# Layer number loaded first, weights issued from ScalarE's queue, ternary matrices prepared one after the other, last sums in early and late parts on TensorE

## The diff under test

At the start: SyncE's queue reads the first layer number before any load and issues the small adapter weights, while ScalarE's queue issues the first sequence's x, then w1T, the convolution's weights and w2T. gamma and beta get a semaphore of their own (s_n0), waited for by the norm and not by the first matmul. w1T and w2T each get their own sum, mean, rounding and clip; the first two rounds of every engine's loop are written out in a new order, with w2T's part behind the second sequence's first work. The second sequence's adapter uses p_c instead of p_a. At the end: planes 2 and 3 are read two sequences at a time, the tiles that hold the planes change places (planes 2 and 3 now in `rows`), TensorE adds x and planes 0 and 1 for all three of its sequences before it waits for planes 2 and 3, and SyncE's queue stores VectorE's five sequences.

```diff
@@ -205,10 +205,11 @@
         home = sb("home", [P, YR], I32)
         assert len(yr) == YR
         rows_f = rows[:].rearrange("p t k d -> p (t k d)")
-        planes = [[rows_f[:, (k * NB + b) * LAST:(k * NB + b + 1) * LAST] for b in range(NB)] for k in range(2)]
-        planes.append([flat(a[:]).bitcast(F32)[:, h * LAST:(h + 1) * LAST] for a in (ternary1, ternary2, q2T) for h in range(2)]
-                      + [halves[n][:] for n in ("ga0", "be0")])
-        planes.append([halves[n][:] for n in ("bup", "wup", "ga1", "be1", "wdn", "deq_bc")] + [flat(a[:]) for a in (xf, xfT)])
+        planes = [
+            [flat(a[:]).bitcast(F32)[:, h * LAST:(h + 1) * LAST] for a in (ternary1, ternary2, q2T) for h in range(2)]
+            + [halves[n][:] for n in ("ga0", "be0")],
+            [halves[n][:] for n in ("bup", "wup", "ga1", "be1", "wdn", "deq_bc")] + [flat(a[:]) for a in (xf, xfT)],
+            *([rows_f[:, (k * NB + b) * LAST:(k * NB + b + 1) * LAST] for b in range(NB)] for k in range(2))]
         PE_SUMS = (NB - 3, NB - 2, NB - 1)
 
 
...
@@ -313,6 +316,17 @@
 
         w1f = zb[:, :, :].rearrange("p a b -> p (a b)")
         w2f = sbuf_s[1][:, :, :].rearrange("p a b -> p (a b)")
+
+        def load_x(eng, b):
+            n = b % 2
+            eng.dma_start(xTb[n][:], xT[:, b * S:(b + 1) * S].rearrange("(k p) t -> p k t", p=P)).then_inc(s_x[n], 16)
+            eng.dma_start(xs[:, TB * b:TB * b + TB, :], x[b].rearrange("(j p) d -> p j d", p=P)).then_inc(s_x[n], 16)
+
+        def store(eng, b):
+            eng.dma_start(out[b].rearrange("(j p) d -> p j d", p=P), xs[:, TB * b:TB * b + TB, :]).then_inc(s_out, 16)
+
+        def p_ad(b):
+            return p_c if b == 1 else p_a
 
         block = ctx.enter_context(nc.Block())
 
@@ -324,15 +338,15 @@
                 if b >= 2:
                     sp.wait_ge(s_ya, b - 1)
                     sp.wait_ge(s_q1, b - 1)
-                sp.dma_start(xTb[n][:], xT[:, b * S:(b + 1) * S].rearrange("(k p) t -> p k t", p=P)).then_inc(s_x[n], 16)
-                sp.dma_start(xs[:, TB * b:TB * b + TB, :], x[b].rearrange("(j p) d -> p j d", p=P)).then_inc(s_x[n], 16)
                 r = sp.value_load(id0[0:1, b:b + 1], min_val=0, max_val=l0_w1.shape[0] - 1)
+                if b:
+                    load_x(sp, b)
                 one = bass.ds(r, 1)
                 sp.dma_start(w1b[n][:], l0_w1[one].rearrange("a (k p) n -> p (a k) n", p=P)).then_inc(s_p0[n], 16)
+                sp.dma_start(b1b[n][:], l0_b1[one].rearrange("a n -> n a")).then_inc(s_p0[n], 16)
                 sp.dma_start(w2b[n][:], l0_w2b2[one].rearrange("a k n -> (a k) n")).then_inc(s_p0[n], 16)
-                sp.dma_start(b1b[n][:], l0_b1[one].rearrange("a n -> n a")).then_inc(s_p0[n], 16)
-                sp.dma_start(ga0[n][:], l0_gamma[one].rearrange("a n -> (a n)").partition_broadcast(P)).then_inc(s_p0[n], 16)
-                sp.dma_start(be0[n][:], l0_beta[one].rearrange("a n -> (a n)").partition_broadcast(P)).then_inc(s_p0[n], 32)
+                sp.dma_start(ga0[n][:], l0_gamma[one].rearrange("a n -> (a n)").partition_broadcast(P)).then_inc(s_n0[n], 16)
+                sp.dma_start(be0[n][:], l0_beta[one].rearrange("a n -> (a n)").partition_broadcast(P)).then_inc(s_n0[n], 16)
 
             def load_layer1(b):
                 n = b % 2
@@ -350,10 +364,6 @@
                 sp.dma_start(be1[n][:], l1_beta[one].rearrange("a n -> (a n)").partition_broadcast(P)).then_inc(s_p1[n], 16)
 
             load_layer0(0)
-            sp.dma_start(zb[:, :, :].rearrange("p a b -> p (a b)"),
-                         w1T.rearrange("(k p) f -> p k f", p=P)).then_inc(s_w1, 16)
-            sp.dma_start(convs[:], conv).then_inc(s_conv_w, 16)
-            sp.dma_start(sbuf_s[1][:], w2T.rearrange("(c p) d -> p c d", p=P)).then_inc(s_w2, 16)
             sp.dma_start(router[:], routerT.rearrange("(k p) e -> p k e", p=P)).then_inc(s_small, 16)
             sp.dma_start(rbias[:], router_bias.partition_broadcast(P)).then_inc(s_small, 16)
             load_layer0(1)
@@ -404,10 +414,20 @@
             for k in range(TOP_K):
                 for u, count in enumerate(counts[k]):
                     sp.wait_ge(s_back[u], count)
-                for b in range(NB):
-                    sp.dma_start(planes[k][b].rearrange("p (j d) -> p j d", j=TB),
-                                 done[k * TOK + b * S:k * TOK + (b + 1) * S, :].rearrange("(j p) d -> p j d", p=P)
-                                 ).then_inc(s_planes[k // 2][b], 16)
+                if k < 2:
+                    for b in range(NB):
+                        sp.dma_start(planes[k][b].rearrange("p (j d) -> p j d", j=TB),
+                                     done[k * TOK + b * S:k * TOK + (b + 1) * S, :].rearrange("(j p) d -> p j d", p=P)
+                                     ).then_inc(s_planes[0][b], 16)
+                else:
+                    for b in range(0, NB, 2):
+                        sp.dma_start(rows_f[:, ((k - 2) * NB + b) * LAST:((k - 2) * NB + b + 2) * LAST].rearrange(
+                            "p (j d) -> p j d", j=2 * TB),
+                            done[k * TOK + b * S:k * TOK + (b + 2) * S, :].rearrange("(j p) d -> p j d", p=P)
+                        ).then_inc(s_planes[1][b // 2], 16)
+            for n, b in enumerate(b for b in range(NB) if b not in PE_SUMS):
+                sp.wait_ge(s_sum, n + 1)
+                store(sp, b)
             for n in range(TILES - BACK, TILES):
                 wait_back(sp, n)
             sp.wait_ge(s_out, 16 * NB)
@@ -530,19 +550,19 @@
             pe.wait_ge(s_const, N_CONST)
             pe.wait_ge(s_ident, 2)
 
-            def weight_sums():
-                pe.wait_ge(s_wsum, 2)
-                pe.matmul(p_pair[0][:, 0:2], ones[:], wstat[:], start=True, stop=True).then_inc(s_wtot, 1)
+            def weight_sum(n):
+                pe.wait_ge(s_wsum, n + 1)
+                pe.matmul(p_tok[:, n * 512:n * 512 + 1], ones[:], wstat[:, n:n + 1], start=True, stop=True).then_inc(s_wtot, 1)
 
             p_tok_use = {"sequence": None, "places": 0}
 
             def adapter0_hidden(b):
                 pe.wait_ge(s_x[b % 2], 32 * seq(b))
                 pe.wait_ge(s_p0[b % 2], N_P0 * seq(b))
-                if b:
-                    pe.wait_ge(s_deq, b)
+                if b >= 2:
+                    pe.wait_ge(s_deq, 1 if b == 2 else b)
                 for k in range(DK):
-                    ins = pe.matmul(p_a[0:A0, 0:S], w1b[b % 2][:, k, :], xTb[b % 2][:, k, :],
+                    ins = pe.matmul(p_ad(b)[0:A0, 0:S], w1b[b % 2][:, k, :], xTb[b % 2][:, k, :],
                                     start=k == 0, stop=k == DK - 1)
                 ins.then_inc(s_hT, 1)
 
@@ -550,8 +570,8 @@
 
                 pe.wait_ge(s_hr, b + 1)
                 for j in range(TB):
-                    pe.matmul(p_a[:, j * D:(j + 1) * D], ident[:], xs[:, TB * b + j, :], start=True, stop=False)
-                    ins = pe.matmul(p_a[:, j * D:(j + 1) * D], hT[:, j * P:(j + 1) * P], w2b[b % 2][:],
+                    pe.matmul(p_ad(b)[:, j * D:(j + 1) * D], ident[:], xs[:, TB * b + j, :], start=True, stop=False)
+                    ins = pe.matmul(p_ad(b)[:, j * D:(j + 1) * D], hT[:, j * P:(j + 1) * P], w2b[b % 2][:],
                                     start=False, stop=True)
                 ins.then_inc(s_ya, 1)
 
...
@@ -597,6 +617,8 @@
 
             def hidden_by_token(b, j):
                 pe.wait_ge(s_silu, NP * (b + 1))
+                if b == 0:
+                    pe.wait_ge(s_wscale, 2)
                 if b:
                     pe.wait_ge(s_x1, TB * (b - 1) + j + 1)
                 if j == 0:
@@ -626,6 +648,8 @@
                 pe.wait_ge(s_x1, TB * (b + 1))
                 if b:
                     pe.wait_ge(s_lg, b)
+                else:
+                    pe.wait_ge(s_deq, 2)
                 for k in range(DK):
                     for j in range(TB):
                         ins = pe.transpose(p_c[:, k * S + j * P:k * S + (j + 1) * P],
@@ -692,10 +716,24 @@
                                         start=t == 0, stop=t == hi - 1)
                 ins.then_inc(s_pre, 1)
 
-            for i in range(NB + 4):
+            adapter0_hidden(0)
+            weight_sum(0)
+            adapter0_out(0)
+            adapter0_hidden(1)
+            adapter0_out(1)
+            adapter0_quant(0)
+            token_scales(0)
+            weight_sum(1)
+            up_pair(0, 0)
+            up_pair(0, 1)
+            adapter0_quant(1)
+            token_scales(1)
+            up_pair(0, 2)
+            adapter0_hidden(2)
+            up_pair(0, 3)
+            up_pair(1, 0)
+            for i in range(3, NB + 4):
                 run(adapter0_out, i - 1)
-                if i == 1:
-                    weight_sums()
                 run(ffn_out, i - 4, 0)
                 run(quant_by_channel, i - 4, 1)
                 run(conv_pair, i - 3, 3)
@@ -796,13 +834,19 @@
```

(127 more changed lines are left out.)

## What the kernel has to compute

```python
# first half
h = relu(x @ W1[id0] + b1[id0]);  a = x + h @ W2[id0] + b2[id0]
z = layernorm(a) * gamma[id0] + beta[id0]
h = bit_linear(z, w1)               # rows rounded to 8 bits, w1 to -1, 0, 1 by its mean magnitude
h = silu(depthwise_conv1d(h, conv_w, conv_b))     # three taps along the tokens, 1024 channels
x = x + bit_linear(h, w2)
# second half
z = relu(x @ down_w[id1] + down_b[id1]);  y = x + z @ up_w[id1] + up_b[id1]
xf = layernorm(y) * ln_g[id1] + ln_b[id1]
combine = route(xf)                 # 16 experts in 4 groups, 4 experts for each token
out = sum over e of combine[:, e:e+1] * (silu(xf @ w_gate[e].T) * (xf @ w_up[e].T)) @ w_down[e].T
x = x + out

def weight_quant(w):
    scale = 1.0 / clip(mean(abs(w)), 1e-5)
    return clip(round(w * scale), -1, 1) / scale
```

## Baseline

| | us |
|---|---|
| time, median of 3 runs (lowest to highest) | 392.94 (392.75 to 394.05) |
| the profiled execution: its time, its span | 393.72, 391.9 |
| PE busy | 321.1 (82%) |
| DVE busy | 275.3 (70%) |
| ACT busy | 202.5 (52%) |
| POOL busy | 178.8 (46%) |
| first matmul of the first sequence (from the span's start) | 12.65 |
| first reduction of w1T, of w2T | 15.14, 18.37 |
| first dequantization (L1085) | 37.63 |
| first term of the last sums on PE, last store issued | 367.29, 389.26 |

### One profiled run, no edit

How to read it: one execution, slowest core, us unless ns; L and a number is a source line. 1 busy time by engine, 2 the same in 40 slices (tenths; PEclk the granted TensorE clock), 3 DMA queues, 4 the chain that set the end, 5 groups by cost and what they waited for, 6 DMA issues and landing times.

```text
span 391.9 us, 7203 instructions
## 1 busy us (share of the span) xinstructions
PE 321.1 (82%) x1791; PEld 252.9 (65%) x1791; DVE 275.3 (70%) x911; ACT 202.5 (52%) x403; POOL 178.8 (46%) x223
## 2 busy tenths in 40 slices
PE   0517498999999796897496588999999999999766
PEld 0314276787878584686385366878888888888332
DVE  0371859999999999989956846783455555555880
ACT  1073638767888872799327346555444444434001
POOL 3410000221212104868477527777777777766500
PEclk9999579999999898999869578999999999999969
DMA  3922523653758301526162184797865543897962
GB/s 85 298 77 73 109 87 91 221 170 104 231 149 197 71 0 37 126 91 140 42 151 94 67 224 156 214 232 229 269 188 151 171 146 110 253 297 287 318 219 107
DMA packets 56247, 61.52 MB, mean 157 GB/s; under 512 B 10882, under 2 KB 51341, under 8 KB 56208
## 3 DMA queue, kind: packets, MB, share of 16 engines
q1 hardware_dynamic: 47168, 42.11, 39.9%
q0 software_dynamic: 6864, 16.86, 12.2%
q10 hardware_dynamic: 2176, 2.10, 1.5%
HBM read 39.85 MB, written 23.15 MB: 161 GB/s over the span
## 4 chain that ended last, share of the span: by engine, by line
DVE 37%; PE 34%; issue 8%; POOL 7%; DMA 6%; SPq 3%; ACT 3%; DVEq 0%; POOLq 0%; ACTq 0%
PE p_tok L740 13%; PE p_tok L762 6%; DVE cb L1096 5%; DVE q L1110 5%; DVE gb L1085 4%; POOL done L519 4%; PE p_pair L731 4%; PE p_tok L804 3%; DVE cb L1101 3%; DMA act<-in_w2T 3%; DVE ya L1049 2%; POOL sent L486 2%; DMA deq_bc<-done 2%; DVE ya L1045 2%; SPq L408 1%
## 5 line engine op out<-in xcount | busy, mean ns | idle before, releaser
L740 PE MATMUL p_tok<-gate_up,x1T 128*128 x316 | 83.3, 387 | 0.1
L486 POOL DMA_INDIRECT sent<-rows,dest x64 | 64.0, 1000 | 28.4 <-issue 18.0
L1318 DVE SCALAR_TENSOR_TENSOR ya<-zk,act,p_tok 128x128 f32<-128x128 f32 x79 | 27.4, 347 | 50.9 <-ACT zk L931 49.9
L740 PEld LDWEIGHTS p_tok<-gate_up,x1T 128*128 128x128 f32 x316 | 55.2, 195 | 4.8 <-issue 0.5
L762 PE MATMUL p_tok<-down,za 128*128 x158 | 48.4, 389 | 0.0
L812 ACT ACTIVATE x1T<-p_pair 128x256 f32<-128x256 f32 x79 | 30.2, 382 | 34.4 <-PE p_pair L731 33.8
L931 ACT ACTIVATE zk<-p_tok 128x128 f32<-128x128 f32 x79 | 21.9, 278 | 36.0 <-PE p_tok L740 36.0
L519 POOL DMA_INDIRECT done<-zb,home x31 | 31.1, 1004 | 10.9 <-issue 4.6
L731 PE MATMUL p_pair<-ident,act 128*128 128x128 f32 x158 | 31.0, 280 | 5.1 <-DMA act<-sent 5.1
L731 PEld LDWEIGHTS p_pair<-ident,act 128*128 128x128 f32 x158 | 22.4, 145 | 13.4 <-issue 6.0
L831 ACT ACTIVATE cb<-gb,convs 128x256 f32<-128x256 f32 x48 | 26.1, 593 | 6.0 <-DVE gb L1085 5.7
(11 more groups left out here) (229 smaller groups left out, 743.9 us busy)
## 6 DMA issues: line engine op xcount, KB each, us to landing
act<-sent SPq DMA_DIRECT2D x79, 129.0 KB, 2.6
gate_up<-in_gate_upT SPq DMA_DIRECT2D x4, 1024.0 KB, 8.1
rows<-done SPq DMA_DIRECT2D x16, 256.0 KB, 6.9
sent<-pad SPq DMA_DIRECT2D x17, 129.0 KB
xTb<-in_xT SPq DMA_DIRECT2D x8, 256.0 KB, 3.0
xs<-in_x SPq DMA_DIRECT2D x8, 256.0 KB, 3.5
ga<-in_l_gamma SPq DMA_DIRECT2D x16, 128.0 KB
be<-in_l_beta SPq DMA_DIRECT2D x16, 128.0 KB
```

The source lines that it names most:

```text
L486: pool.indirect_dma_start(out=sent[:, :], in_=rows[:, t % RT, c, :], in_offset=None, out_offset=bass.IndirectOffsetOnAxis(ap=dest[:, t, c: ...
L740: ins = pe.matmul(p_tok[:, n % 2 * 512:n % 2 * 512 + 2 * HI], xTe[n % 2][:, k, :], gate_up[:, bass.ds(e, 1), k, :], start=k == 0, stop=k = ...
L1318: dve.scalar_tensor_tensor(he[n % 2], sg[n % 2], xr[n % XR][:, D + 1:D + 2], p_tok[:, n % 2 * 512 + HI:n % 2 * 512 + 2 * HI], ALU.mult, AL ...
```

## Measured

Change in run time: -4.2%.

| | before | after |
|---|---|---|
| median, us (lowest to highest) | 392.97 (392.75 to 394.05) | 376.85 (376.57 to 377.08) |
| span of the profiled execution, us | 391.9 | 374.8 |
| mean granted TensorE clock | 0.929 | 0.935 |

The ratio is 0.9584, with a 95% interval of 0.9565 to 0.9603: 16.1 us less.

What follows compares the result with a forecast made beforehand. Bound by the start's chain of waits over the second weight matrix's load and the end's sums of the last planes on TensorE; 5.5 and 7.5 make 13 us, 392.9 to 380.0 us, range 375.5 to 386.0.

Steps and rivals of the forecast that it cites:

- 5.5 us at the start: Start, loads reordered and split over two queues: 5.5 us of about 10 kept, carrying through to the experts.
- 7.5 at the end: End, last planes summed on TensorE: last store at about 381.7 instead of 389.26, 7.5 us less.
- nine early terms, six late ones in 5.2 us: End, TensorE: nine terms fill the time to about 375, six left take 5.2 us, to 380.6 instead of 388.6.
- VectorE's last sum would not move: End, VectorE: its last sum still ends at 381.1, so the last store goes at about 381.7.
- the first dequantization would end near 27 to 28: Start: layer number loaded first, large matrices on ACT's queue; first matrix lands near 9, first dequantization ends near 27 to 28.
- only 5.5 would be kept: Start: second matrix's rounding (1.99) sits behind second sequence on ACT, its clip holds VectorE; 5.5 of about 10 us kept.
- the third sequence's statistics were put near 48: Start: the third sequence's statistics begin near 48 instead of 53.36.
- The strongest way to be slower: Start and end: late small weights, VectorE stalls over 10 us, later paired planes take back the end's gain: 395; slower 0.02.

## Looking back

### Why the prediction was right, and where its size was off

**The direction and the time.** The prediction said that the kernel gains in two separate places, 5.5 us at the start and 7.5 at the end, 13 in all, 380.0 us in a range of 375.5 to 386.0. The measured time is 376.85 us, 16.1 less than before (ratio 0.9584, interval 0.9565 to 0.9603): inside the range, and 3.15 below the likeliest value. The end came as it was worked out. The start won about 7 us where 5.5 were forecast, and its account did not hold in two steps: what brings the first dequantization forward, and what is lost behind it. That the start's share came so near is in part luck.

**The main cause.** Two waits were taken out. At the end TensorE did three terms of its last sums, waited 5.12 us for the late planes, and did the other twelve, the first three at half clock. Now it does nine ahead of the late planes. With everything else of the change kept and only this order put back, the kernel took 383.86 us, 7.0 more than the 376.85, and between the two traces the end grew from 17.5 to 24.0 us. At the start the statistics of the second sequence's adapter stood in front of the first dequantization on VectorE, which stood still for 8.58 us before them (36.66; the dequantization ran at 37.63). That adapter's first product stood in TensorE's list behind the first sequence's token scales, with which it shares one PSUM bank, and ran at 30.67. In another bank and ahead of them it runs at 16.87, and the dequantization at 27.76. With only that adapter put back late and in the same bank, the kernel took 384.37 us (ratio 0.9826), no better than the kernel before with the end's change alone (383.96 us, 0.9810).

**The end: right.** The forecast was nine early terms, six late ones in 5.2 us, and 7.5 us less. Six terms took 5.42, and the stretch from TensorE's first term to the end of the span shrank by 7.1 us; the end's change put alone into the kernel before gave 7.7 us (391.68 to 383.96). The forecast that VectorE's last sum would not move also held: counted from TensorE's first term it starts at 13.15 us both times (367.29 to 380.44, 357.34 to 370.49). The clock was part of it. After an idle stretch of 5.12 us the first three late terms of before ran at a granted clock of 0.50, the 1.2 GHz level, for 5.29 us, and all twelve at a mean of 0.79 over 13.35 us. The six of after ran at 1.00, the 2.4 GHz level, with 0.31 us of idle time ahead of them. With the old order of the terms put into the new kernel, an idle stretch of 4.48 us was again followed by a clock of 0.50, for 5.28 us. The Trainium skill, "TensorE: Matmul & The Clock Gate", section "HAM oscillation — how this bites in real kernels", describes the same thing, a wait for a DMA that lets the clock fall so that the next products start slow; this case's traces agree (a clock of 0.50 after 5.12 and 4.48 us of waiting for the planes).

**The start: the steps that failed.** The forecast was that with the early loads the first dequantization would end near 27 to 28, and that of about 10 us won there only 5.5 would be kept, because the rounding of the second matrix stood behind the second sequence on ScalarE and its clip would hold up VectorE; the third sequence's statistics were put near 48.

The time of the dequantization came out (27.76 to 28.45, and it started at 37.63 before), but not from the loads alone, which are all that the forecast gives for it: with the new loads in the old order it started at 35.91, and with everything changed except the second sequence's adapter at 35.53. The forecast does not speak of that adapter, so its figure was in part luck.

The loss behind it did not come as forecast. The statistics started at 44.59, 8.8 us earlier than before, and the expert tiles 9.1 us earlier. From the first dequantization to these statistics it took 16.83 us, and 16.69 in a kernel that took both matrices together at the front of the lists, with no rounding or clip in that stretch: these two cost next to nothing, where 4.5 us had been charged. What the new order did lose there, it lost in ScalarE's list. The second sequence's row scales were ready at 31.40, and ScalarE rounded its rows only at 34.97, behind a part of the convolution, a table load and the first sequence's silu; in the kernel before the two were 41.90 and 41.93. The copy of the second sequence's token scales then started 10.68 us after the first dequantization, against 8.86 to 8.87 in three traces of the old order: 1.8 us lost. VectorE's one long stop, 3.87, lies in this stretch and is for a product behind those rows (4.14 with both matrices up front). No run took this apart further.

A part of the 8.8 us is chance, by the clock. From the start of the third sequence's output product to the statistics it was 1.93 us at a granted clock of 1.00 in the kernel after, against 3.66 at 0.52 before. But the old order also gave 2.10 at 0.92 (with the new loads alone) and 3.07 at 0.63 (with the end's change alone).

**How sure the size is.** Between jobs the kernel before moved from 392.97 to 391.68 us, and the same start code began the expert tiles at 227.04 in one profile and at 224.00 in another; the new start began them at 217.92 and 218.15. The best measure of the start lies within one job: the new start with the old order of the last terms took 383.86 us beside 391.68 for the kernel before, 7.8 less (6.1 to 8.7 by the interval of the ratio), of which 0.6 belongs to the rest of the end's change. That is about 7.2 us, 5.5 to 8.1. The 7.1 between the kernel with the end's change alone (383.96) and the kernel after (376.85) agrees; by ratios across jobs it would be 9. So the start's 5.5 was probably too small, but it lies at the edge of what these runs allow. With the 7.7 of the end that makes 14.9 of the 16.1 us; the rest is as much as the kernel before itself moved between jobs.

**What of the start did it: no single part.** The new loads put alone into the kernel before gave 1.9 us (389.83 of 391.68); the new order with the old loads gave 2.5 (381.50 against 383.96); together they give about 7. With the loads alone, w1T's reduction began at 9.86 instead of 15.14, but the product for the means waited in TensorE's list until 18.35 behind an output product that hung on small weights, and VectorE then stood still for 8.85 until the second sequence's adapter was done. With the order alone, the order had nothing to work on before w1T's reduction at 14.06. Taking the matrices together again, with all else kept, cost 2.3 us by the times and 4.0 by the ratios (379.12, ratio 0.9687), because the mean of w1T then waits in VectorE's list behind w2T, which landed 4.4 us after w1T's reduction had begun. The Trainium skill, "PSUM — Partial Sum Buffer", section "Engine vs sequencer instructions", says that ScalarE's, VectorE's and GpSimd's queues are strictly first in, first out, and that matmuls keep program order. The traces agree: VectorE's 8.85 us of idle time ended with the statistics that stood ahead of the dequantization, not with the dequantization's own input, a product that ended at 31.60, 3.4 us earlier.

**The strongest way to be slower.** Late small weights and stalls behind the second matrix, with paired late planes that land later, were to cost everything (395 us). The small weights were indeed what TensorE's first product waited for (10.66, before 12.65; in other executions of the same loads up to 12.28, and with the old loads from 11.50 on), but neither the stalls nor the late landing came: the late terms started 8.3 us after the first term (365.64 and 357.34), against 8.0 before (375.25 and 367.29).

### What to carry to other kernels

Earlier loads pay only if the lists behind them can use the data: look, for each engine, at what stands ahead of the instruction that the early data feeds, and at the PSUM bank it needs. Two changes that give 1.9 and 2.5 us alone gave about 7 together, so a load change that measures as nearly nothing should be tried once more with the order that it feeds. Where an engine sums parts that arrive at different times, let it do the early parts of all sums before it waits for the late part of the first: here that was worth 6.5 us, some of it clock. And a difference between the traces of two kernels says something only where it is larger than that between two traces of the same code: for the old start that was 3 us.

### What the runs showed of the hardware

Two transfers of 1 MB, issued on ScalarE's queue at 1.71 and 2.75, ran beside the small adapter weights of SyncE's queue, and the first sequence's first product still waited for a transfer of 65 KB until 10.66, 6.6 us after its issue at 4.08. In five traces with these loads that wait ended 5.6 to 6.8 us after the issue. With the large matrices behind them on the same queue, the last small transfer (128 KB, issued at 6.64 in the kernel before) was waited for until 12.65, and in three traces the wait ended 4.9 to 6.0 us after the issue. So in these runs a second queue did not by itself bring the small loads in sooner after their issue.

The granted clock did not rise at the same point of the same work. Three kernels with the same order of TensorE's work there had TensorE busy for 5.36 us of the 6.8 us before the third sequence's output product, at a granted clock of 0.50, and the stretch from that product to the statistics then ran at 0.52, 0.63 and 0.92, in 3.66, 3.07 and 2.10 us.
